# Fewer idle products ahead of four steps of TensorE

## The chip, the cores and the metric

The kernel runs on the 8 cores of one Trainium2 chip. Each core computes one image of a batch of 8 from its own copy of the weights; no core waits for another. The time is that of the slowest core, in microseconds of the device. Three runs of the kernel before took 204.65, 205.54 and 207.97 us: median 205.54 us.

## The reference

An image is x of 192 channels by 32 x 32 pixels. Two layers follow each other, each added to its input:

```
x = x + swin(gn(x))        # layer 0
x = x + channel(gn(x))     # layer 1
gn(v):    mean and variance over groups of 6 channels and all pixels; (v - m) / sqrt(var + 1e-5)
swin(v):  roll by 4 pixels, windows of 8 x 8, layernorm over channels, q/k/v, 8 heads of softmax attention,
          projection, roll back, + v, layernorm, 192 -> 768 -> gelu -> 192
channel(v): layernorm over channels, 1x1 to q,k,v, 3x3 per channel, q and k normalised over pixels,
          relu(q k^T * temperature) per head over channels, pooled and 3x3/5x5/7x7 paths of v, 1x1 out
```

The change touches only the beginning of each layer: the group norm (one statistic for 6 channels, so a sum across partitions), and the path from the normalised image to tokens, their layernorm, and back to channels.

## The kernel before

Channels lie on partitions: X0 holds 128 of them, X1 the other 64, 1024 pixels each. TensorE (PE) does every product, every transpose and the sums across partitions. Each engine runs its own list of steps, written out by hand (PE_STEPS, ACT_STEPS, DVE_STEPS), and semaphores tie them together. PSUM is eight banks in a ring; `claim` waits for the bank that a step is to write.

The steps in their order on PE, with the names used below:

- **Idle products.** Ahead of the first group sums PE multiplies a tile of ones (`filler`, 128x512, set by VectorE at 0.9 us) FILLERS times (line 894). Ahead of some later steps `claim` multiplies the identity by itself, 128x128, as often as the table KEEP_CLOCK says (lines 586 to 593). Nobody reads the results. An idle product in fp32 has two records in the trace.
- **Group sums** ("gn", h for layer h): four products of 2 columns. VectorE (DVE) has made the statistics `gst` ahead of it, and after it makes mean and variance (L1273 to L1279); GpSimd (POOL) makes the scales `grs`, `gnb` (L507, L509).
- ScalarE (ACT) and DVE then write the normalised, rolled image `g` (L996, L1440), half 0 and then half 1. ACT has the upper parts of the q and k weights (`wq`, `wk`, L1015) ahead of that in its list and the wv and w1 weights (`wv`, `w1s`) behind it.
- **First transposes** ("in", h): half h of `g` to tokens, 8 transposes (L644, L647). DVE takes the layernorm statistics of the tokens (L1294 to L1288), POOL the scales, and ACT writes `nrm` (L996), two blocks at a time.
- **Folds** ("fold", ...): products of one column that carry shifts of the layernorms into biases.
- **Back to channels** ("bk", h): 8 transposes of `nrm` (L658). ACT copies upper parts (`up`, `both`, L999) and DVE the lower parts (`low`, `both`, L1315).
- **q and k** of half 0: four steps of five products of 512 columns, each waiting for the lower parts and for the split weights (`wk` by DVE, L1303). DVE then writes `kT` (L1357) and splits `wv` (L1303).

PE's order at the start is: idle products, sums, idle products, in 0, fold v, fold k, 2 idle products, in 1, idle products, bk 0, idle products, fold q, fold w1, then the q and k steps of half 0. While these run, POOL makes 36 diagonals `diag_v` (L526) in one go; they are wanted only in layer 1, from 132 us on.

At the other end of layer 0 stand the last folds ("fold", "wl", 1), idle products, the second group sums ("gn", 1), ten idle products, and the transposes of layer 1 ("in2", 0).

Of the kernel before, what the change touches and what calls it, by code (L numbers as in the profile page):

```python
# [79 lines left out]

LOWER_AT = 2

KEEP_CLOCK = {("fold", "q"): 8, ("in", 0, 0): 20, ("in", 1, 0): 2, ("bk", 0, 0): 12,
              ("fold", "q"): 4, ("gn", 1): 10, ("in2", 0, 0): 10,
              ("bkl", 0, 0): 5, ("proj", Q0, 0): 6, ("proj", VT, 0): 8}
FILLERS = 12
FOLD_WL = (range(0, 2), range(2, 5))
EDGES_LATE = 8

# [118 lines left out]
def swin_and_channel_attention(nc, x, first_in, wqkv_in_d, w1_in_d, wl_in_d, late_in, wp1_in, pool_in, up_in, chmask_in, y):  # L208
    ctx = ExitStack()
    with ctx:  # L210
# [370 lines left out]
        def _(pe):  # L581
            def mm(dst, lhsT, rhs, start=True, stop=True):
                return pe.matmul(dst, lhsT, rhs, start=start, stop=stop, skip_group_check=True)  # L583

            def claim(use):


                bank = ps.claim(pe, use)
                for _ in range(KEEP_CLOCK.get(use, 0)):
                    mm(bank[:, 0:128], ident, ident)  # L590
# [347 lines left out]
            pe.wait_ge(s_filler, 1)  # L938
            for _ in range(FILLERS):
                mm(ps.bank(("gn", 0))[:, :], filler[:, 0:128], filler[:, :])  # L940
# [816 lines left out]
```

## Time and profile before

| | |
|---|---|
| median of 3 runs | 205.54 us (204.65 to 207.97) |
| the profiled execution | 205.07 us; its slowest core spans 203.3 us |
| spans of the eight cores | 203.3, 203.3, 203.1, 200.6, 200.5, 200.6, 200.0, 201.0 us |
| mean granted clock of TensorE | 0.974, 0.974, 0.973, 0.983, 0.983, 0.983, 0.988, 0.983 |
| busy on the slowest core | PE 92%, DVE 76%, ACT 53%, POOL 50% |
| chain that ended last, by engine | PE 47%, DVE 26%, ACT 9%, issue 8% |

A span runs from a core's first to its last instruction; 1.8 us of the execution lie around it. A busy share counts idle products as work like any other. "Granted clock" is the share of full speed (1.00 is 2.4 GHz, 0.50 is 1.2 GHz) that TensorE was given. In a timeline each line is a run of like instructions: its start, the time until its last ends, engine, line, output<-inputs, and the number of records; in brackets stands idle time ahead of it and what ended that. Ends of products are modelled, so neighbouring lines overlap a little; the time a group takes is best read as the distance of its start to the start of the next.

### The profile page before, as it was taken

How to read it: one execution, taken by the hardware profiler on the slowest of the kernel's cores; microseconds unless marked ns; L12 is line 12 of the kernel's file. 1: busy time of each engine (PE TensorE's matmuls, PEld its weight loads, DVE VectorE, ACT ScalarE, POOL GpSimd, SP SyncE). 2: the span in 40 equal slices, each digit the busy share in tenths (PEclk: the TensorE clock that was granted, in tenths of full speed). 3: DMA queues.
4: the chain of work that ended last, by engine and by line, in shares of the span. 5: the costliest groups of instructions: out<-in, count | busy, mean ns of one | idle time of the engine just before them, and what ended most of it. 6: DMA issues, size and time to landing. Idle time of an engine off the chain costs nothing.

```text
span 203.3 us, 3656 instructions; the slowest of 8 cores (200.0 to 203.3 us)
## 1 busy us (share of the span) xinstructions
PE 186.7 (92%) x1331; PEld 145.4 (72%) x1331; DVE 154.1 (76%) x347; ACT 108.5 (53%) x219; POOL 101.0 (50%) x154
## 2 busy tenths in 40 slices
PE   7999999998999999999999798999998799998490
PEld 3469998886999888687797586877776588754120
DVE  0616632799999786988955749999999999765952
ACT  2037744335757739252002662798899976876000
POOL 8001499900045330004922890029999898959600
PEclk9999696999999999999999999999999999999969
DMA  5999000000000000000000000000005980000004
GB/s 134 261 321 283 23 2 0 5 0 3 3 3 0 3 0 0 0 5 0 0 0 0 3 0 0 3 0 2 0 0 120 202 169 0 2 0 0 0 0 158
DMA packets 2468, 8.67 MB, mean 43 GB/s; under 512 B 361, under 2 KB 510, under 8 KB 2450
## 3 DMA queue, kind: packets, MB, share of 16 engines
q1 hardware_dynamic: 2450, 8.43, 16.0%
q8 instruction: 11, 0.18, 0.4%
q14 instruction: 7, 0.06, 0.1%
HBM read 5.17 MB, written 0.79 MB: 29 GB/s over the span
## 4 chain that ended last, share of the span: by engine, by line
PE 47%; DVE 26%; ACT 9%; issue 8%; POOL 3%; DMA 3%; SPq 1%; DVEq 0%; ACTq 0%; POOLq 0%
PE bank L583 44%; DMA v_edges<-v_upper 3%; DVE scores L1365 3%; DVE mx L1363 2%; DVE hid_lower L1399 2%; POOL image L567 2%; DVE kT L1357 1%; PE bank L866 1%; DVE wls L1303 1%; DVE wv L1303 1%; DVE V L436 1%; DVE hid_upper L1397 1%; POOL rs L516 1%; DVE w1s L1303 1%; PE bank L644 1%
## 5 line engine op out<-in xcount | busy, mean ns | idle before, releaser
L583 PE MATMUL bank<-first_constants 128*128 128x128 f32 x154 | 20.1, 286 | 0.0
L583 PEld LDWEIGHTS bank<-first_constants 128*128 128x128 f32 x154 | 18.7, 199 | 0.2
L516 POOL TENSOR_TENSOR rs<-ve,neg_half 128x2 f32<-128x2 f32 x12 | 8.4, 696 | 18.7 <-DVE ve L1287 18.2
L567 POOL TENSOR_TENSOR image<-image,h 128x512 f32<-128x512 f32 x8 | 10.2, 1288 | 13.7 <-ACT h L1163 13.7
L1529 DVE SCALAR_TENSOR_TENSOR bank<-vt_padded,first_constants,bank 128x512 f32<-128x512 f32 x23 | 15.6, 746 | 0.0
L574 POOL TENSOR_TENSOR hp_tail<-hp_tail,h 128x512 f32<-128x512 f32 x10 | 13.5, 1353 | 3.3 <-ACT h L1192 2.2
L574 POOL TENSOR_TENSOR hp_tail<-hp_tail,hp 128x512 f32<-128x512 f32 x11 | 14.4, 1307 | 1.6
L583 PE MATMUL bank<-v_edges,diag_hp_edges 128*128 128x512 f32 x48 | 14.5, 431 | 0.0
L583 PE MATMUL bank<-filler 128*128 128x512 f32 x24 | 12.4, 681 | 1.5 <-DVE filler L1423 1.5
L526 POOL TENSOR_TENSOR diag_v<-first_constants,tap_weights 128x128 fp32r<-128x128 f32 x36 | 13.3, 409 | 0.0
L1080 ACT ACTIVATE hid<-bank,bias 128x512 f32<-128x512 f32 x12 | 7.9, 687 | 6.8 <-PE bank L583 6.8
L1508 DVE SCALAR_TENSOR_TENSOR image<-raw,first_constants,image 128x512 f32<-128x512 f32 x16 | 11.1, 760 | 0.0
L583 PEld LDWEIGHTS bank<-filler 128*128 128x128 f32 x24 | 5.2, 222 | 7.8 <-issue 6.4
L567 POOL TENSOR_TENSOR image<-image,hp 128x512 f32<-128x512 f32 x8 | 10.2, 1287 | 0.0
L583 PEld LDWEIGHTS bank<-v_edges,diag_hp_edges 128*128 128x128 f32 x48 | 8.4, 190 | 2.3 <-issue 0.8
L539 POOL CAST w_upper<-late_constants 128x768 fp32r<-128x768 f32 x1 | 0.8, 824 | 18.3 <-PE bank L583 18.3
L996 ACT ACTIVATE h<-X,gnb,grs 128x512 f32<-128x512 f32 x2 | 1.5, 806 | 15.0 <-POOL gnb L509 15.0
L1508 DVE SCALAR_TENSOR_TENSOR bank<-raw,first_constants,bank 128x512 f32<-128x512 f32 x14 | 9.4, 746 | 0.0
L549 POOL MEMSET raw_vt_upper<- 128x612 f32 x1 | 0.6, 617 | 17.6 <-DVE hid_upper L1397 17.6
L583 PE MATMUL bank<-both,w1s 128*128 128x512 f32 x24 | 9.3, 390 | 0.0
L583 PE MATMUL bank<-raw_v_upper,diag_v 128*128 128x512 f32 x36 | 8.9, 406 | 0.0
L507 POOL TENSOR_TENSOR grs<-gve,neg_half 128x2 f32<-128x2 f32 x2 | 1.5, 754 | 14.9 <-DVE gve L1279 14.9
(287 smaller groups left out, 556.1 us busy)
## 6 DMA issues: line engine op xcount, KB each, us to landing
late_constants<-in_late SPq DMA_DIRECT2D x1, 996.0 KB
w_in<-in_w SPq DMA_DIRECT2D x1, 768.0 KB, 11.3
wqkv_in<-in_wqkv SPq DMA_DIRECT2D x1, 704.0 KB, 9.1
wl_in<-in_wl SPq DMA_DIRECT2D x1, 640.0 KB, 14.9
v_edges<-v_upper SPq DMA_DIRECT2D x2, 315.0 KB, 5.5
v_edges<-v_lower SPq DMA_DIRECT2D x2, 315.0 KB, 6.1
v_edges<-v_upper SPq DMA_DIRECT2D x2, 288.0 KB, 3.7
v_edges<-v_lower SPq DMA_DIRECT2D x2, 288.0 KB, 5.6
```

The costliest lines, as they stand in the source:

```text
L516: chain.done(gp.tensor_tensor(rs[:, h, own], ve[:, h, own], neg_half[:, own], ALU.pow))
L526: gp.tensor_tensor(dst[:, part, k, :], one, w.broadcast_to(list(one.shape)), ALU.mult).then_inc(done, 1)
L567: gp.tensor_tensor(dst, dst, image(products[n % RING]), ALU.add).then_inc(taps_kq, 1)
L574: gp.tensor_tensor(acc, products[0] if n == 1 else acc, products[n % RING], ALU.add).then_inc(products_added, 1)
L583: return pe.matmul(dst, lhsT, rhs, start=start, stop=stop, skip_group_check=True)
L1080: act.activation(hid[:, n % GELU_RING, :], ps.wait_full(act, step)[:, :], ACT.Gelu, bias=bias[:, 4 + m:5 + m]).then_inc(ps.freed(step), 1)
L1303: dve.scalar_tensor_tensor(dst[:, 2 * kt + 1, :], src[:, kt, :], gamma[:, kt:kt + 1], dst[:, 2 * kt, :].bitcast(F32), ALU.mult, ALU.subtra ...
L1363: chain.done(dve.tensor_reduce(mx[:, h, r, :], bank, AX_X, ALU.max))
L1365: dve.tensor_tensor(sp[:, h, r, :].rearrange("p (a k) -> p a k", k=WT), bank, mx[:, h, r, :].unsqueeze(2).broadcast_to([128, NWIN, WT]), A ...
L1399: dve.tensor_tensor(hidl[:, h, m, :], own, hidu[:, h, m, :].bitcast(F32), ALU.subtract).then_inc(hidl_ready, 1)
L1508: op = dve.scalar_tensor_tensor(dst, pix, vec[:, col:col + 1], acc, ALU.mult, ALU.add)
L1529: op = dve.scalar_tensor_tensor(dst, pix, w, acc, ALU.mult, ALU.add)
```

## The change

Four numbers change. The table is a Python dict in which the key ("fold", "q") stood twice, as 8 and as 4; the later one counts, so 4 idle products stood ahead of the fold of q.

```
-KEEP_CLOCK = {("fold", "q"): 8, ("in", 0, 0): 20, ("in", 1, 0): 2, ("bk", 0, 0): 12,
-              ("fold", "q"): 4, ("gn", 1): 10, ("in2", 0, 0): 10,
+KEEP_CLOCK = {("in", 0, 0): 11, ("in", 1, 0): 2, ("bk", 0, 0): 5, ("gn", 1): 6, ("in2", 0, 0): 10,
               ("bkl", 0, 0): 5, ("proj", Q0, 0): 6, ("proj", VT, 0): 8}
-FILLERS = 12
+FILLERS = 6
```

In TensorE's list, from its start to the first transposes (`filler` is the tile of ones, `gst` the statistics; `first_constants` alone is the identity by itself, an idle product; `g` is the normalised image). Before:

```order
L583 MATMUL bank<-filler 128x512 x12
L583 MATMUL bank<-gst,first_constants 128x2 x4
L583 MATMUL bank<-first_constants 128x128 x20
L644 MATMUL bank<-first_constants,g 128x128 x4
L647 MATMUL bank<-first_constants,g 128x64 x4
```

And of the change (its lines have numbers one lower):

```order
L582 MATMUL bank<-filler 128x512 x6
L582 MATMUL bank<-gst,first_constants 128x2 x4
L582 MATMUL bank<-first_constants 128x128 x11
L643 MATMUL bank<-first_constants,g 128x128 x4
L646 MATMUL bank<-first_constants,g 128x64 x4
```

Six of the wide products and nine of the narrow ones are gone; nothing else stands in another place.

Further on in TensorE's list, from the second first-transposes to the first column of the fold of q (`nrm` is the normalised tokens, `wqkv_in` the loaded weights). Before:

```order
L647 MATMUL bank<-first_constants,g 128x64 x4
L583 MATMUL bank<-first_constants 128x128 x12
L658 MATMUL bank<-first_constants,nrm 128x128 x2
L658 MATMUL bank<-first_constants,nrm 64x128 x2
L658 MATMUL bank<-first_constants,nrm 128x128 x2
L658 MATMUL bank<-first_constants,nrm 64x128 x2
L583 MATMUL bank<-first_constants 128x128 x4
L583 MATMUL bank<-first_constants,wqkv_in 128x1
```

And of the change:

```order
L646 MATMUL bank<-first_constants,g 128x64 x4
L582 MATMUL bank<-first_constants 128x128 x5
L657 MATMUL bank<-first_constants,nrm 128x128 x2
L657 MATMUL bank<-first_constants,nrm 64x128 x2
L657 MATMUL bank<-first_constants,nrm 128x128 x2
L657 MATMUL bank<-first_constants,nrm 64x128 x2
L582 MATMUL bank<-first_constants,wqkv_in 128x1
```

Seven are gone ahead of the transposes back to channels, and all four behind them.

## Rows read from the trace of the kernel before

**Rows 1.** The page's head: span, instructions, and the spans of all cores.

```profile
span 203.3 us, 3656 instructions; the slowest of 8 cores (200.0 to 203.3 us)
```

**Rows 2.** Timeline of TensorE on core 1: start us, us, engine, line, operands, records.

```profile
1.46 12.40 PE L583 MATMUL bank<-filler 128*128 128x512 f32 x24 [1.46 <-DVE filler L1423]
13.69 0.95 PE L583 MATMUL bank<-gst,first_constants 128*128 128x2 f32 x8
14.50 4.71 PE L583 MATMUL bank<-first_constants 128*128 128x128 f32 x40
19.05 0.60 PE L644 MATMUL bank<-first_constants,g 128*128 128x128 f32 x4
...
22.29 1.06 PE L644 MATMUL bank<-first_constants,g 128*128 128x128 f32 x4
...
23.89 3.77 PE L583 MATMUL bank<-first_constants 128*128 128x128 f32 x24
27.50 1.04 PE L658 MATMUL bank<-first_constants,nrm 128*128 128x128 f32 x8
28.38 1.06 PE L583 MATMUL bank<-first_constants 128*128 128x128 f32 x8
...
31.42 0.71 PE L583 MATMUL bank<-up,wq 128*128 128x512 f32 x2
```

**Rows 3.** Timeline of VectorE on core 1.

```profile
9.54 0.16 DVE L1266 TENSOR_TENSOR gst<-gst,gsq 128x2 f32<-128x2 f32 x1
...
29.84 0.75 DVE L1315 TENSOR_TENSOR both<-bank,both 64x256 fp32r<-64x256 f32 x2
...
36.81 1.41 DVE L1357 TENSOR_SCALAR kT<-bank,bias 128x512 f32<-128x512 f32 x2 [4.75 <-PE bank L583]
```

**Rows 4.** Timeline of ScalarE on core 1.

```profile
11.61 0.91 ACT L1015 ACTIVATE wq<-wqkv_in,gammas 128x256 fp32r<-128x256 f32 x2 [9.38 <-DMA wqkv_in<-in_wqkv]
12.42 0.89 ACT L1015 ACTIVATE wk<-wqkv_in,first_constants 128x256 fp32r<-128x256 f32 x2
16.70 2.63 ACT L996 ACTIVATE g<-X,gnb,grs 128x448 f32<-128x448 f32 x6 [3.38 <-POOL gnb L509]
...
19.93 1.75 ACT L1015 ACTIVATE w1s<-w_in,first_constants 128x768 fp32r<-128x768 f32 x2
...
23.24 0.91 ACT L996 ACTIVATE nrm<-bank,nb,rs 128x192 f32<-128x192 f32 x2 [0.17 <-POOL nb L519]
```

**Rows 5.** The page's DMA issues: KB each, us from issue to landing.

```profile
w_in<-in_w SPq DMA_DIRECT2D x1, 768.0 KB, 11.3
```

**Rows 6.** Stretches of core 1: us, PE, PEld, DVE, ACT, POOL busy (records), PEclk, DMA, GB/s.

```profile
22.25:25.66 3.41, 3.41 (x18) 2.96 (x17) 1.93 (x13) 2.50 (x6) 1.55 (x3) 0.50 0.01 2
...
32.49:35.90 3.41, 3.41 (x10) 2.64 (x9) 0.00 (x0) 0.69 (x1) 3.41 (x10) 0.50 0.00 0
```

**Rows 7.** A stretch of core 3: its four q and k steps.

```profile
32.11:36.76 4.65, 4.65 (x22) 3.80 (x22) 1.63 (x5) 1.15 (x3) 4.65 (x13) 1.00 0.00 0
```

**Rows 8.** Timeline of GpSimd on core 1.

```profile
26.99 13.29 POOL L526 TENSOR_TENSOR diag_v<-first_constants,tap_weights 128x128 fp32r<-128x128 f32 x36
```

**Rows 9.** Tile wv on core 1: ns min/median/max, first and last start us.

```profile
L1303 DVE SCALAR_TENSOR_TENSOR wv<-wqkv_in,first_constants,wv x2: 407/1344/2282, 38.2 to 40.4; 128x192 fp32r<-128x192 f32 x2
```

**Rows 10.** Tile wk on core 1.

```profile
L1303 DVE SCALAR_TENSOR_TENSOR wk<-wqkv_in,first_constants,wk x2: 615/624/633, 30.6 to 31.2; 128x256 fp32r<-128x256 f32 x2
```

**Rows 11.** Timeline of TensorE on core 1 around the second group sums.

```profile
103.47 2.48 PE L583 MATMUL bank<-first_constants 128*128 128x128 f32 x20
105.79 0.95 PE L583 MATMUL bank<-gst,first_constants 128*128 128x2 f32 x8
106.60 2.48 PE L583 MATMUL bank<-first_constants 128*128 128x128 f32 x20
109.53 0.63 PE L644 MATMUL bank<-first_constants,h 128*128 128x128 f32 x4 [0.45 <-ACT h L996]
```

**Rows 12.** Timeline of VectorE on core 1 at that place.

```profile
104.92 0.16 DVE L1266 TENSOR_TENSOR gst<-gst,gsq 128x2 f32<-128x2 f32 x1
```

## The prediction

> **What bounds the kernel now.** I read the page's head first, then the chain of work that ended last, then the timelines of the engines at the places of the change, then the granted clock in stretches, and last two single tiles. The head gives a span of 203.3 us on the slowest core, core 1, while others end at 200.0 [rows 1]. The profiled execution took 205.07 us, so 1.8 us lie around the span; the median of the runs, 205.54, is 0.5 above it. The chain runs on TensorE without a break from 1.46 to the first kT at 36.81, and from there mostly on VectorE. So what TensorE does before 36.81 sets the end, if nothing else takes its place. A busy TensorE proves nothing here, since idle products count as work: the reader is to see in the timelines when the work behind each of them was ready.
>
> - Group sums: the statistics are done at 9.54 + 0.16 = 9.70 [rows 3], the sums start at 13.69 [rows 2]. Wide idle products fill the 4.0 us between.
> - First transposes, half 0: ScalarE starts the image at 16.70 and needs some 1.15 of its 2.63 us for half 0 [rows 4], so about 17.85; the transposes start at 19.05 [rows 2].
> - Back to channels: the last half of the tokens is written at 23.24 + 0.91 = 24.15 [rows 4]; the transposes start at 27.50, behind 24 records of idle products [rows 2].
> - The q steps: the lower parts are ready at 29.84 + 0.75 = 30.59 [rows 3]; the first q product starts at 31.42 [rows 2].
> - Second group sums: statistics at 105.08 [rows 12], sums at 105.79 [rows 11].
>
> At every one of the places the work was ready before the idle products were through. Removing them therefore shortens the chain, until the next wait shows.
>
> **The sum, on core 1's own time.**
>
> 1. *Six wide idle products less.* The 24 records take 12.40 us [rows 2]. The 12 kept end at 7.7 if all are alike, and at 9.7 if each kept one is twice as slow as each removed one. The statistics come at 9.70, so they set the time either way. Sums then run 9.75 to 10.56 instead of 13.69 to 14.50: 3.9 us earlier, and TensorE may idle ahead of them.
> 2. *The image.* From the sums' start to ScalarE's start of the image it was 16.70 - 13.69 = 3.0, so it could start at 12.75. But ahead of it ScalarE makes wq and wk from weights that land at 11.61, until 13.31 [rows 4]. This is the wait that comes next. The image starts at 13.35, 3.35 earlier, and half 0 is there at 14.5.
> 3. *Nine idle products less.* 40 records took 19.05 - 14.50 = 4.55, or 0.114 each [rows 2]. The 22 left take 2.5 and end at 13.1, hidden; at half clock, 0.213 each (below), 4.7, to 15.3. So the transposes start at 14.5 to 15.3 instead of 19.05. I take 14.6, 4.45 earlier: a clock that falls part of the way through is still covered.
> 4. *Up to the second transposes' end* nothing is changed: 23.89 - 19.05 = 4.84, of which the last part ran at half clock already, from 22.25 [rows 6]. New end 19.4. The gain stays 4.45.
> 5. *Seven idle products less.* The 24 records took 27.50 - 23.89 = 3.61, partly at half clock: in the 3.41 us to 25.66, which begin with the transposes, 18 records are seen [rows 6]. Of the 3.61, 1.77 lie before 25.66 and 1.84 behind it, where 16 records fit at 0.114; the 8 others make 0.22 each. Ten records take 1.1 or 2.2, so to 20.5 or 21.6. The tokens: the image ends on ScalarE at 16.0, then come wv (0.8) and w1s (1.75) [rows 4], to 18.5; w1s's load is 11.3 us in flight [rows 5], issued right behind the one that landed at 11.61, so it is there by about 14. Then two pieces of nrm at 0.91, the second held by GpSimd's scales as before: 20.3. They start between 20.5 and 21.6 instead of 27.50; I take 21.2, 6.3 earlier.
> 6. *No idle products ahead of the fold of q.* The four gave 29.27 - 28.38 = 0.9 us. But the q products wait for the lower parts, which came 30.59 - 28.40 = 2.2 behind the end of the transposes, and the first q product 3.0 behind it [rows 2, 3]. So 0.8 is gained, and VectorE's lower parts are what is late next. q starts at 24.3 instead of 31.42: 7.1 earlier, less if the transposes themselves run at half clock (0.9).
> 7. *The clock in the q and k steps.* Before, 3.41 us of them ran at 0.50 [rows 6]; core 3 was spared and took 4.65 us for the four [rows 7]. Core 1 took 31.42 to 37.70, 6.28, so the slow stretch costs 1.6. It began after folds of one column on a TensorE that was not idle a moment, and these folds remain. So I expect one such stretch here too, on the core that ends last. Bounds: 1.6 back, if none comes, to 1.7 more, if there are two. With 0.4 off for the half-clock transposes of point 6, kT starts at 30.1 instead of 36.81: 6.7 earlier.
> 8. *wv on VectorE.* GpSimd's 36 diagonals run 26.99 to 40.28 [rows 8]. VectorE's first wv piece, started at 38.2, took 2282 ns, to 40.5, just behind the end of the run; the other, after the run, took 407 [rows 9]. The wk pieces, early in the run, took 0.62 each, with a third more elements than wv's [rows 10]. So an operation on two tiles of SBUF slips in early in the run but waits for its end when it comes in the last two or three microseconds. In the changed kernel the run starts 26.99 - 23.89 = 3.1 behind the second transposes, at 22.5, and ends at 35.8; wv comes 1.4 behind kT's start, at 31.5, two microseconds ahead of the bad zone. 2282 + 407 ns become 1.2 us: 1.5 gained. Everything behind it is VectorE's chain, which moves as a whole.
> 9. *Four idle products less ahead of the second sums.* Eight records of 0.116 would give 0.9, but the statistics are ready only 0.7 ahead of the sums: 0.65 gained.
>
> Sum for core 1: 6.7 + 1.5 + 0.65 = 8.9 us.
>
> **But the time is the slowest core's.** The quick cores had neither the slow stretch in q and k [rows 7] nor the long wv, and ended up to 3.3 us sooner [rows 1]. They gain at the start as well, by points 1 to 6 and 9, but from a shorter time, and each can meet a slow stretch anew: what they win is about 5 to 6 us. The last of eight then ends near 195.4, not at 194.4; I take 7.9 off. 205.07 - 7.9 = 197.2 us.
>
> **Two rules against the change.** The first: TensorE's clock fell to 0.50 here with the engine busy throughout [rows 6], behind products of one column. The Trainium skill, page "TensorE: Matmul & The Clock Gate", section "Why this matters for your kernels", advises to keep TensorE busy without pauses between bursts, as a paused one falls back to half clock. By that rule the idle stretches that this change opens, ahead of the sums and from 13.1 to 14.5, are the danger: it gives the rival "half clock throughout" below, 202 instead of 197.2. The second: the wait of wv was 2.28 us, several of GpSimd's 0.37 us pieces long [rows 8, 9]. The Trainium skill, page "SBUF — State Buffer", section "SBUF: two separate sides", has whoever starts first hold the shared ports for one instruction, the other being blocked so long; by that a two-tile operation loses some 0.4 us at most wherever it falls, and the rival "GpSimd holds wk" is out. wv's row speaks against it.
>
> **The rivals.**
>
> - *One slow stretch more than I count*, at the start or at the second sums. There TensorE would run 20 records at 0.22 instead of 0.114, 4.4 us instead of 2.48, with 0.45 of slack behind them [rows 11], and slower transposes: 1.5 to 2. Fewer dense products stand there now, which speaks for it; that the clock held at both sums before speaks against it. 197.2 + 1.8 = 199.0.
> - *Half clock throughout*, from the sums to the k steps. 22 records at 0.213, 10.6 to 15.3; from first to second transposes 3.24 us [rows 2] and some 1.0 more, to 19.5; second transposes 1.6, to 21.1; ten records 2.2, to 23.3; back to channels 1.8, to 25.1; the wait 2.2, to 27.3; q and k at 1.9 times core 3's 4.65, 8.8: done at 36.1, or 34.5 if the clock returns on the way, instead of 37.70. wv then meets the end of GpSimd's run again. Gain with point 9: 2.2 to 3.9, so 201.2 to 202.9. If loads of weights halve too, the 16 and 20 records of one column at 0.11 cost 1.8 and 2.2 more, and no gain is left. Against it: idle products and transposes at half clock brought the clock back at 25.66 [rows 6].
> - *GpSimd holds wk.* This is the one that ends slower. If a two-tile operation is held for the rest of the run wherever it meets it, wk, wanted at 23.5, waits until 35.8 and is split at 36.5. TensorE has idled meanwhile and runs the two k steps at half clock, 4.3 us: kT at 40.9, 4.1 later than before. wv, now behind the run, gives 1.5 back and point 9 0.65: 2.0 slower, 207.0, and 210 with slow stretches later on. It is slower than before as soon as the hold lasts beyond 10 us. For it: wv was held to the end of the run [rows 9]. Against it: wk met the run before as well, 3.6 us into it, and took 0.62 a piece [rows 8, 10].
> - *No gain*: something that no view shows holds the q steps at 31. I found nothing that could: 205.
> - *The change does less than it says*: the doubled key is counted as the 4 that applied, and the lists of both kernels show the counts. I leave it out.
>
> **Chances.** The forecast, with the slow stretches that I count or one less: 0.62. One more: 0.24. Half clock throughout: 0.08, of it 0.05 within 2%. GpSimd holds wk: 0.03, of it 0.02 slower by over 2%. No gain: 0.03. The range: without any slow stretch 197.2 - 1.6, and 0.8 for the spread of the cores, is 194.8; at the top it takes in the second case and ends at the better edge of the third, 201.0. Two percent, about what a measurement of this kernel can tell from no change, is 4.1 us, so the border is 201.4. Faster: 0.62 + 0.24 + 0.03 = 0.89; same 0.05 + 0.01 + 0.03 = 0.09; slower 0.02.
>
> **What would show it.** Sums at about 9.8 and first transposes at 14.5, on ScalarE's heels: points 1 to 3. Back to channels at about 21, the first q product at 24.3 and kT at about 30. The wv pieces together 1.2 us. Second sums 0.05 behind their statistics. Wrong would be: a granted clock of 0.50 over more than two stretches before kT; a q product that starts much more than 2.2 behind the transposes; a two-tile VectorE operation of over a microsecond beside the diagonals.

## The result: 202.66 us, a third of the gain that was forecast

| | before | changed |
|---|---|---|
| median of 4 runs (of the kernel before one more than above) | 205.21 us (204.65 to 207.97) | 202.66 us (202.09 to 202.76) |
| ratio | | 0.988 [0.984, 0.992] |
| profiled execution, slowest core's span | 205.07, 203.3 us | 202.7, 200.9 us (core 4) |
| mean granted clock on that core | 0.974 | 0.949 |

The change makes the kernel faster by 1.2%, which is less than the 2% that counts as a difference here. 197.2 us was forecast, with 194.8 to 201.0 as the range: the result lies outside it. Some executions of a kernel, and three of f2's four below, are over 1.5% longer than its quickest or have one die slower at a lower clock: medians take in all runs, ratios leave these out.

Core 4 is the slowest core of the changed kernel, as core 1 was before; the changed kernel's lines have numbers one lower than in [rows 1 to 12].

The first view is that of the cores of the changed kernel: the span and the mean granted clock of each.

```profile
core 1: 200.7 us, clock 0.948
...
core 4: 200.9 us, clock 0.949
...
core 7: 194.2 us, clock 0.974
```

Seven cores span 197.9 to 200.9 us, and one, core 7, 194.2: what the prediction had for a core that gets the whole gain. So the question is what core 7 was spared. TensorE's timeline on core 4 answers to [rows 2]:

```profile
1.46 8.19 PE L582 MATMUL bank<-filler 128*128 128x512 f32 x12 [1.46 <-DVE filler L1422]
9.48 1.02 PE L582 MATMUL bank<-gst,first_constants 128*128 128x2 f32 x8
10.37 2.70 PE L582 MATMUL bank<-first_constants 128*128 128x128 f32 x22
15.02 0.66 PE L643 MATMUL bank<-first_constants,g 128*128 128x128 f32 x4 [1.95 <-ACT g L995]
...
17.33 0.57 PE L582 MATMUL bank<-first_constants,wqkv_in 128*128 128x1 f32 x2
...
20.79 2.50 PE L582 MATMUL bank<-first_constants 128*128 128x128 f32 x10
23.08 1.56 PE L657 MATMUL bank<-first_constants,nrm 128*128 128x128 f32 x8
...
26.83 0.70 PE L582 MATMUL bank<-up,wq 128*128 128x512 f32 x2
...
37.78 0.74 PE L582 MATMUL bank<-wv,up 128*128 128x192 f32 x2 [1.70 <-DVE wv L1302]
```

The sums come 4.2 us earlier, the first transposes 4.0, the transposes back to channels 4.4, the q products 4.6. And then there is a wait that was 0.17 us on core 1 of the kernel before: TensorE idles 1.70 us for wv. The DMA that brings the q, k and v weights and ScalarE's start of the image answer to [rows 4]:

```profile
12.28 0.91 ACT L1014 ACTIVATE wq<-wqkv_in,gammas 128x256 fp32r<-128x256 f32 x2 [10.03 <-DMA wqkv_in<-in_wqkv]
13.09 0.89 ACT L1014 ACTIVATE wk<-wqkv_in,first_constants 128x256 fp32r<-128x256 f32 x2
13.88 2.61 ACT L995 ACTIVATE g<-X,gnb,grs 128x448 f32<-128x448 f32 x6
```

The wait is seen best on VectorE. Its timeline on core 4, then the same steps on core 7:

```profile
28.07 0.18 DVE L1329 TENSOR_SCALAR bias<-bias 128x2 f32<-128x2 f32 x1
32.21 1.41 DVE L1356 TENSOR_SCALAR kT<-bank,bias 128x512 f32<-128x512 f32 x2 [3.96 <-PE bank L582]
...
33.60 4.13 DVE L1302 SCALAR_TENSOR_TENSOR wv<-wqkv_in,first_constants,wv 128x192 fp32r<-128x192 f32 x2
```

```profile
25.39 0.18 DVE L1329 TENSOR_SCALAR bias<-bias 128x2 f32<-128x2 f32 x1
28.07 1.41 DVE L1356 TENSOR_SCALAR kT<-bank,bias 128x512 f32<-128x512 f32 x2 [2.50 <-PE bank L582]
...
29.46 1.07 DVE L1302 SCALAR_TENSOR_TENSOR wv<-wqkv_in,first_constants,wv 128x192 fp32r<-128x192 f32 x2
```

4.13 us for the two pieces on core 4, 1.07 on core 7. The view of the tile wv on core 4 (ns, least, median and most) answers to [rows 9], GpSimd's timeline to [rows 8]:

```profile
L1302 DVE SCALAR_TENSOR_TENSOR wv<-wqkv_in,first_constants,wv x2: 406/2102/3797, 33.6 to 37.3; 128x192 fp32r<-128x192 f32 x2
```

```profile
23.88 13.30 POOL L525 TENSOR_TENSOR diag_v<-first_constants,tap_weights 128x128 fp32r<-128x128 f32 x36
```

The first piece was issued at 33.60, 9.7 us into GpSimd's run, and was through at 37.40, just behind the run's end at 37.18. This is called a hold below. It came on every core but core 7 (3.8 to 5.5 us for the piece); in the kernel before, on three (2.3 to 2.6 us). From the first kT to the second, the held cores took 13.8 to 15.5 us, core 7 10.77; before, the held cores took 12.3 to 12.6, the others 10.8.

The second thing is the clock. The stretches of half clock on core 4 up to 50 us (columns as in [rows 6]):

```profile
17.31:24.14 6.83, 6.83 (x33) 6.31 (x33) 3.27 (x21) 3.87 (x8) 3.64 (x9) 0.50 0.35 109
27.55:30.96 3.41, 3.41 (x9) 2.65 (x9) 0.67 (x3) 1.11 (x3) 3.41 (x10) 0.50 0.00 0
37.79:41.20 3.41, 3.41 (x13) 3.22 (x14) 3.31 (x7) 0.91 (x3) 0.00 (x0) 0.50 0.00 0
```

13.7 us against 6.8 before [rows 6]. The first is twice as long; the third begins right after TensorE idled for wv.

At the second group sums all went as reckoned: the sums start 0.22 us behind the start of the statistics' last step, where it was 0.87 [rows 11, 12].

```profile
102.46 0.16 DVE L1265 TENSOR_TENSOR gst<-gst,gsq 128x2 f32<-128x2 f32 x1
```

```profile
102.68 1.05 PE L582 MATMUL bank<-gst,first_constants 128*128 128x2 f32 x8
```

**The balance**, core 4 against the forecast for core 1 (span 203.3 - 8.9 = 194.4 us): kT 2.1 us late (32.21 for 30.1); first kT to second 3.0 late (13.8 for 10.8); from there to the second statistics 0.6 late (56.5 us, 55.8 before); the second sums, to their end, 0.1 late (1.27 us from the statistics' start, 1.82 before, so 0.55 won for the 0.65 forecast); from there to the end 0.6 late (97.1 us, 96.5 before). Sum 6.4, to 200.8. The hold of wv is the largest item: from the end of wv to the second kT VectorE took 8.3 us on core 4, as on core 1 before, so the 3.0 lies in wv.

### The profile page after: what moved, and what is told of

Same layout as the page of the kernel before. It is cut to its first block, busy times and chain, and to the rows that moved or that the text cites. A ratio compares the mean times of both kernels' runs of the same rounds, so it can differ in the third digit from the quotient of the medians.

```text
span 200.9 us, 3536 instructions; the slowest of 8 cores (194.2 to 200.9 us)
## 1 busy us (share of the span) xinstructions
PE 182.0 (91%) x1271; PEld 141.5 (70%) x1271; DVE 156.4 (78%) x347; ACT 108.1 (54%) x219; POOL 101.1 (50%) x154
## 4 chain that ended last, share of the span: by engine, by line
PE 43%; DVE 23%; ACT 11%; issue 8%; DMA 8%; POOL 3%; SPq 2%; DVEq 0%; ACTq 0%; POOLq 0%
PE bank L582 38%; DMA wqkv_in<-in_wqkv 5%; DMA v_edges<-v_upper 3%; DVE wv L1302 2%; DVE hid_lower L1398 2%; POOL image L566 2%; DVE wls L1302 1%; PE bank L865 1%; DVE scores L1364 1%; DVE mx L1362 1%; DVE hid_upper L1396 1%; PE bank L643 1%; POOL rs L515 1%; DVE w1s L1302 1%; DVE bst L1385 1%
## 5 line engine op out<-in xcount | busy, mean ns | idle before, releaser
L566 POOL TENSOR_TENSOR image<-image,h 128x512 f32<-128x512 f32 x8 | 10.2, 1294 | 13.7 <-ACT h L1162 13.7
L1528 DVE SCALAR_TENSOR_TENSOR bank<-vt_padded,first_constants,bank 128x512 f32<-128x512 f32 x23 | 15.5, 741 | 0.0
L582 PE MATMUL bank<-first_constants 128*128 128x128 f32 x106 | 15.3, 300 | 0.0
L582 PEld LDWEIGHTS bank<-first_constants 128*128 128x128 f32 x106 | 13.9, 210 | 0.2
L525 POOL TENSOR_TENSOR diag_v<-first_constants,tap_weights 128x128 fp32r<-128x128 f32 x36 | 13.3, 409 | 0.0
L566 POOL TENSOR_TENSOR image<-image,hp 128x512 f32<-128x512 f32 x8 | 10.2, 1290 | 0.0
L582 PE MATMUL bank<-filler 128*128 128x512 f32 x12 | 8.2, 852 | 1.5 <-DVE filler L1422 1.5
L1191 ACT ACTIVATE h<-vt_padded,first_constants 128x512 f32<-128x512 f32 x12 | 8.7, 730 | 0.1
L1398 DVE TENSOR_TENSOR hid_lower<-hid,hid_upper 128x512 fp32r<-128x512 f32 x12 | 8.3, 693 | 0.4
```

Source lines behind the costliest of these rows:

```text
L525: gp.tensor_tensor(dst[:, part, k, :], one, w.broadcast_to(list(one.shape)), ALU.mult).then_inc(done, 1)
L566: gp.tensor_tensor(dst, dst, image(products[n % RING]), ALU.add).then_inc(taps_kq, 1)
L1191: act.activation(image(products[n % RING]), vtp[:, dy:dy + HR, dx:dx + W], ACT.Copy, scale=vec[:, col:col + 1]).then_inc(products_ready, 1)
L1398: dve.tensor_tensor(hidl[:, h, m, :], own, hidu[:, h, m, :].bitcast(F32), ALU.subtract).then_inc(hidl_ready, 1)
L1528: op = dve.scalar_tensor_tensor(dst, pix, w, acc, ALU.mult, ALU.add)
```

## The experiments

The lists of kernels below were each run on one chip, beside the kernel before. A ratio is to the kernel before on that chip, with its 95% interval; its median there was 206.68, 205.0, 204.7 and 204.91 us for the four lists, so times of different lists compare to about 1 us only. The expectations set theories against each other under letters; a letter behind a result names the one that the run bears out.

### Is it the hold of wv, and what ends it?

**e1: the wv split right behind the wk split.**

```
-DVE_STEPS: ... ("lower", "wk"), ("fold", "q"), ("qk", 0), ("fold", "w1", 0), ("lower", "wv"), ...
+DVE_STEPS: ... ("lower", "wk"), ("lower", "wv"), ("fold", "q"), ("qk", 0), ("fold", "w1", 0), ...
```

> The changed kernel, with VectorE's split of wv put right behind its split of wk (before it: the biases of q; kT and the bias of w1 stood between them). Theory A (the lost time is a hold of VectorE's wv split, which reads two SBUF tiles, by GpSimd's run of 36 diagonal products): in both traces the wk split, less than 4 us into that run, was never held (484 to 784 ns a piece), while the wv split, 6.5 us or more behind wk, was held to the end of the run on every core but one (3.8 to 5.5 us). So here the wv split takes 0.5 to 0.8 us a piece, TensorE finds wv ready when the k products end, kT0 to kT1 falls from 13.8-15.5 us to 10.8-11.5 us on every core, and the kernel takes 198.5 to 200.5 us. Theory B (the lost time is the half clock of TensorE in the stretch of q and k, and the hold only lies beside it): kT0 to kT1 stays at 12.5 us or more and the time at 202 to 203 us. If what decides the hold is that SOME two-input operation comes late in the run, nothing else of the kind is left in it, and A's numbers stand.

Measured: 198.98 us, ratio 0.965 [0.955, 0.975]. The wv pieces took 0.55 us each (tile wv on core 1):

```profile
L1302 DVE SCALAR_TENSOR_TENSOR wv<-wqkv_in,first_constants,wv x2: 549/550/550, 27.2 to 27.6; 128x192 fp32r<-128x192 f32 x2
```

First kT to second took 10.8 us on all eight cores. Theory A. Ahead of kT six cores were at half clock for 10.2 us in all, no less than in the changed kernel (10.2 us on four cores, 3.4 to 6.8 on the others), so that is not what cost these 3.7 us.

**e2: the same move on the kernel before.**

> The kernel before, with the same move of the wv split right behind the wk split. Theory A: the hold there was shorter (2.3 to 2.6 us on cores 0 to 2, none on cores 3 to 7), so the gain is at most 1.5 us on the cores that were held and nothing on the others, which ended 1 us or so earlier: 203.5 to 204.8 us against 205.2. If A holds for both kernels, the changed kernel with the move is 4 to 5 us faster than this one, which is about the gain that the prediction had for fewer idle products without the hold. Theory B: 205 us, and the changed kernel with the move stays within 2.5 us of it.

Measured: 204.93 us, ratio 0.995 [0.991, 1.000]. The time lies 0.1 us above A's band and cannot be told from B's 205. The kTs tell: the 12.3 to 12.6 us between them on the three cores that were held are 10.8 now, on all eight. With the hold out of both kernels, the fewer idle products are worth 204.93 - 198.98 = 5.95 us, where 2.55 were measured with it. That is more than the 4 to 5 that A had, and well over the 2.5 that B allowed.

**e3: the diagonals behind wv.**

```
             gp.wait_ge(s_tapw, 4)
+            gp.wait_ge(s_split, split_at("wv"))
             diagonals(dv[:, :, 0], V_DWV, 9, s_dv)
```

> The changed kernel, with GpSimd's 36 diagonal products made to wait until VectorE has split wv; the order on VectorE is the changed kernel's. Theory A: without the run beside it the wv split takes 0.4 us a piece (407 ns was measured with GpSimd silent), the k products lead to v without a stop, kT0 to kT1 is 10.8 to 11.3 us and the time 198.5 to 200.5 us, unless w1's split at 45 us, now beside the run's end, is held in its turn (1.02 us a piece without a hold), which nothing on TensorE needs before the first hidden layer. Theory B: 202 to 203 us, as kT0 to kT1 stays at 12.5 us or more.

Measured: 199.75 us, 0.972 [0.963, 0.980]. wv was free, at 0.42 us a piece. But the later run met the next operation of this kind. GpSimd's timeline and the tile w1s on core 1:

```profile
31.98 12.93 POOL L525 TENSOR_TENSOR diag_v<-first_constants,tap_weights 128x128 fp32r<-128x128 f32 x36 [10.22 <-DVE wv L1303]
```

```profile
L1303 DVE SCALAR_TENSOR_TENSOR w1s<-w_in,first_constants,w1s x2: 1004/2220/3435, 42.3 to 45.6; 128x768 fp32r<-128x768 f32 x2
```

The first w1 piece was held 2.4 us, until the run ended at 44.9, and so on all eight cores. The hold is not wv's own.

**e4: a gap behind each diagonal.** Each of the 36 waits on the semaphore of the one before.

```
+                        if done is s_dv and (part or k or tile_col == V_DWVT):
+                            gp.wait_ge(done, (18 if tile_col == V_DWVT else 0) + 2 * k + part)
```

> The changed kernel, with each of GpSimd's 36 diagonal products waiting on the semaphore of the one before it, so that no two of them overlap. In the traces they start every 0.37 us, and the held wv split ends with the last. Theory A1 (what holds VectorE is that the products follow each other without a gap, so that GpSimd never gives the way to memory back): the gaps let VectorE in, the wv split takes 0.5 to 1.0 us a piece, and the time is 198.5 to 200.5 us. Theory A2 (VectorE's operation is refused as long as GpSimd has work of this kind in its queue, gap or not): the run grows to 14 to 18 us, the wv split is held to its end, kT0 to kT1 is longer than 14 us and the time 203 to 207 us. Theory B: 202 to 203 us in either case.

Measured: 198.40 us, 0.964 [0.956, 0.972]. The run on core 1 grew from 13.3 to 17.3 us, and wv, at its old place in the middle of it, was free:

```profile
22.48 17.34 POOL L527 TENSOR_TENSOR diag_v<-first_constants,tap_weights 128x128 fp32r<-128x128 f32 x36
```

```profile
L1304 DVE SCALAR_TENSOR_TENSOR wv<-wqkv_in,first_constants,wv x2: 408/482/556, 32.0 to 32.3; 128x192 fp32r<-128x192 f32 x2
```

The outcome is A1's, and A2 falls: with one diagonal every 0.48 us, 0.08 of it idle, in place of one every 0.37 without a pause, wv isn't held. Whether it is the gap itself that frees it is not shown (see the table below).

### Why is wk never held?

The wk split meets the same run and passes, and so does wv on core 7. In e1 wv passed too. What these have in common is that VectorE had worked on SBUF shortly before, or that the run had only just begun. Three kernels, all with the changed kernel's order, add one product to VectorE's list whose result nobody reads:

```
 qk step, ahead of kT, once the first k bank is full:
+    dve.tensor_tensor(filler[:, 0:128], filler[:, 128:256], filler[:, 256:384], ALU.mult)   # h1: two tiles
+    dve.tensor_scalar(filler[:, 0:128], filler[:, 128:256], 2.0, None, ALU.mult)            # h3: one tile
 ahead of the wk split:
+    dve.tensor_tensor(filler[:, 0:128], filler[:, 128:256], filler[:, 256:384], ALU.mult)   # h2
```

> The changed kernel in its own order, with one more product of two SBUF tiles (128 x 128, its result not used) on VectorE, issued as the first k bank is there, just ahead of kT: some 8 us into GpSimd's run, 4 to 5 us behind the wk split and 1.4 us ahead of the wv split. It asks why the wk split is never held and the wv split is. Theory L (a two-tile operation is held once VectorE has had none for some 5 us of the run; it passes while they follow each other closely): the added product comes in after 4 to 5 us and passes (0.3 to 0.7 us), the wv split 1.4 us behind it passes too (0.5 to 0.8 us a piece), kT0 to kT1 is 11 us and the time 198.8 to 200.5 us. Theory P (what counts is the place in the run: whoever comes later than some 6 us into it is held to its end): the added product itself is held from 32 us to the run's end, kT and wv behind it come 0.5 us later than the hold let them before, and the time is 202.5 to 204 us. If the added product passes and the wv split is still held, both fall, and it is the kind or the size of the operation.

Measured: 198.46 us, 0.971 [0.961, 0.980]: an operation more, and 4.2 us less. VectorE on core 1:

```profile
27.41 0.18 DVE L1329 TENSOR_SCALAR bias<-bias 128x2 f32<-128x2 f32 x1
31.55 0.46 DVE L1358 TENSOR_TENSOR filler<-filler 128x128 f32<-128x128 f32 x1 [3.96 <-PE bank L582]
...
33.31 1.07 DVE L1302 SCALAR_TENSOR_TENSOR wv<-wqkv_in,first_constants,wv 128x192 fp32r<-128x192 f32 x2
```

The added product, 8.3 us into the run and 4.0 behind the last such operation, is not held, and wv behind it is not either, on any core. By place in the run (theory P) both would be held.

> Control for the added product: the changed kernel with the same product of two SBUF tiles (128 x 128) on VectorE, but issued just ahead of the wk split instead of just ahead of kT. Theory L (the wv split is held because VectorE had no two-tile operation for 5 us and more before it): the time without one, from the wk split to the wv split, is as long as in the changed kernel, so the wv split is held to the end of GpSimd's run (3.5 to 5 us) and the time is 202.3 to 203.6 us. Theory N (any operation more on VectorE is enough, as it only shifts how the two engines meet): the wv split passes and the time is 198.3 to 200 us.

Measured: 202.45 us, 0.989 [0.980, 0.997], as the changed kernel. Six cores held wv to the run's end. VectorE on core 1:

```profile
27.04 0.18 DVE L1329 TENSOR_SCALAR bias<-bias 128x2 f32<-128x2 f32 x1
...
32.42 4.97 DVE L1302 SCALAR_TENSOR_TENSOR wv<-wqkv_in,first_constants,wv 128x192 fp32r<-128x192 f32 x2
```

So it isn't that any operation more will do: this one came too early.

> Second control: at the place ahead of kT, where the product of two SBUF tiles freed the wv split, a product of one SBUF tile (128 x 128) with a constant instead. Theory L2 (only operations that read two tiles of SBUF take part in the hold): the wv split is held as in the changed kernel, 3.3 to 5 us, and the time is 202.4 to 203.6 us. Theory L1 (any operation of VectorE that reads SBUF counts): it passes, and the time is 198.3 to 200 us, as with the two-tile product.

Measured: 198.24 us, 0.965 [0.957, 0.973]. One tile is enough (L1); L2 falls. VectorE on core 1:

```profile
25.18 0.18 DVE L1329 TENSOR_SCALAR bias<-bias 128x2 f32<-128x2 f32 x1
29.48 0.23 DVE L1358 TENSOR_SCALAR filler<-filler 128x128 f32<-128x128 f32 x1 [4.13 <-PE bank L582]
...
31.02 1.08 DVE L1302 SCALAR_TENSOR_TENSOR wv<-wqkv_in,first_constants,wv 128x192 fp32r<-128x192 f32 x2
```

Call quiet time the time from the end of VectorE's last operation within SBUF (reading and writing no bank; `bias<-bias` or the added product) to the wv split, for e3 to the w1 split. Read from the same rows of every core, with the number of diagonals that GpSimd began in it:

| kernel | cores held: quiet time, diagonals | cores passed: quiet time, diagonals |
|---|---|---|
| before | 3: 5.97 to 6.15 us, 16 or 17 | 5: 4.36 to 4.55 us, 12 |
| changed | 7: 5.30 to 5.58 us, 15 | 1: 3.89 us, 11 |
| h2 | 6: 4.96 to 5.30 us, 14 | 2: 3.85 and 3.87 us, 10 |
| e3 (w1) | 8: 10.46 to 10.48 us, 29 | none |
| h1, h3 | none | 16: 1.30 to 1.32 us, 3 or 4 |
| e4 (gaps) | none | 8: 5.37 to 5.59 us, 12 |

Where there are no gaps, the quiet time sorts the cores without exception. But e4's cores were quiet as long as the changed kernel's, core 1 from the end of this step to wv at 31.98, and passed:

```profile
26.23 0.18 DVE L1331 TENSOR_SCALAR bias<-bias 128x2 f32<-128x2 f32 x1
```

Either the gaps freed them, or what counts is the number of diagonals: that alone sorts all six rows, since e4's slower run began only 12. No run parts these two. Other operations within SBUF fit either reading. The added products of h1 and h3 passed after at most 4.18 us and 11 diagonals. The wk split of the kernel before passed on five cores 5.10 to 5.27 us behind VectorE's last such operation, but only 4.17 to 4.34 us of that, 12 or 13 diagonals, lay inside GpSimd's run: quiet ahead of the run doesn't count.

kT, and the bias step just ahead of wv, which read a bank, do not break the quiet. Also open is whether the wk split or the tiny bias step that ends 0.3 us behind it is the operation to count from.

### What does each part of the change bring, and what does the clock take?

Here the early wv split of e1 keeps the hold out. f1, f2 and f3 each set one part of the change back; f4 goes further than the change. Theory T is that an idle product costs its time, theory C that it gives some of it back in clock. e1's own figures: 198.98 us, 0.965; median of the core spans of all its runs 194.6 us.

**f1: FILLERS 6 -> 12.**

> The changed kernel with the wv split behind the wk split (so that no hold lies over the comparison; 198.98 us, first image transposes at 13.6 to 14.8 us, q products at 23.8 to 26.4 us), and 12 instead of 6 idle products ahead of the first group sums. Theory T (an idle product costs the time that it takes on the path, at the clock of its stretch): the sums begin at 13.7 us instead of 9.3 to 10.5, the first transposes at 17.5 to 18, all behind them 3.4 us later: 202.0 to 202.8 us. Theory C (idle products give the later steps a better clock, and taking them away gives part of the gain back): the clock is at full speed through more of the stretch from the transposes to q, one of the two or three half-clock stretches there goes, and the time is 1 to 2 us less than T's: 200.5 to 201.7 us.

Measured: 202.94 us, 0.986 [0.978, 0.994]; median core 197.4. The sums came at 13.3 to 14.8 us, and four cores had one half-clock stretch less than most had in e1. The time is 0.1 above T's band: the first part is worth 4.0 us in the time, 2.8 on the median core.

**f2: ("in", 0, 0) 11 -> 20.**

> The changed kernel with the wv split behind the wk split (198.98 us), and 20 instead of 11 idle products ahead of the first image transposes. In that kernel 11 of them end 0.65 us before the image is there. Theory T: nine more at 0.25 us are 2.2 us, of which 0.65 us fall in the wait: the first transposes come 1.6 us later and the time is 200.3 to 201.0 us. Theory C: they keep TensorE at full clock in the next stretch, the two half-clock stretches that began at 16 to 17 us become one, which gives back some 1.5 us by q: 198.6 to 199.8 us.

Measured: 200.73 us, but from 196.04 to 203.58, too uneven for a ratio; the median core was 193.2 us, 1.4 better than e1's. In the profiled execution the first transposes came 0.65 us later than in e1 on the median core (T had 1.6). Up to kT four cores had one half-clock stretch or none and four had two, 6.8 us in all; in e1 six had 10.2 us. Core 0 (stretches, columns as in [rows 6]):

```profile
9.00:23.19 14.19, 14.13 (x124) 13.58 (x124) 10.00 (x49) 11.73 (x28) 6.07 (x15) 1.00 0.73 229
23.19:26.60 3.41, 3.41 (x9) 2.63 (x9) 2.00 (x6) 1.62 (x4) 3.41 (x9) 0.50 0.01 2
```

q began there at 22.96 us; in e1 no core had it before 23.8. On the median core q came 1.5 us earlier (24.2 for 25.8). Theory C for the typical core. But the time is the slowest core's: in this execution core 5 was at half clock from 47.0 to 57.2 us, among the scores, and spanned 199.7 us, while in the quickest one, of 196.04, no core spanned more than 194.3. What the second part does to the time stays open.

**f3: ("bk", 0, 0) 5 -> 12, ("fold", "q") 0 -> 4.**

> The changed kernel with the wv split behind the wk split (198.98 us), and 12 instead of 5 idle products ahead of the second transposes (to channels) and 4 instead of none ahead of the fold of q. Core 7 of that kernel ran 5 of them at half clock in 2.50 us, and they ended just as the transposes began, 2.2 us after ScalarE's last normalised tokens. Theory T: seven more at 0.25 to 0.50 us and four more at 0.25 to 0.50 us all lie on the path: q comes 2.7 to 5.5 us later and the time is 201.7 to 204.5 us. Theory C: with 12 and 4 the clock is back at full speed by q as in the kernel before, where the way from the first transposes to q took 12.4 us on core 1 against 11.6 us here on core 7 and 10.2 us on core 4: 199.5 to 201.0 us.

Measured: 203.17 us, 0.987 [0.981, 0.994]; median core 196.9, 2.3 worse. The time lies in T's band, but the trace doesn't bear out its step: q came at 25.6 to 27.8 us, in the mean 1.6 us later than in e1 and not 2.7 to 5.5, as part of the way was at full clock again (C). In the profiled execution core 5, at half clock from 49.7 to 60.0 us, spanned 200.9 us, the next core 198.0. Neither theory holds whole.

**f4: ("bk", 0, 0) 5 -> 0.**

> The changed kernel with the wv split behind the wk split (198.98 us), and no idle product at all ahead of the second transposes (to channels). Theory T: the 5 that are left took 2.50 us at half clock and ended when the transposes began, 2.2 us after ScalarE had the tokens ready; without them the transposes begin 1.2 to 2.2 us earlier, and the time is 197.0 to 197.9 us. Theory C: TensorE then idles ahead of the transposes, the half clock reaches further into q and k (24 to 31 us), whose products take 0.63 us instead of 0.40 us, and what was gained is given back: 198.7 to 200.0 us.

Measured: 198.62 us, 0.968 [0.963, 0.973]: as e1, and 0.1 below C's band. The transposes back to channels came at 18.4 to 20.1 us instead of 20.4 to 22.5, but four cores then ran at half clock without a break. Core 7:

```profile
17.77:28.01 10.24, 10.20 (x43) 8.87 (x42) 5.95 (x22) 6.74 (x18) 8.35 (x22) 0.50 0.21 63
```

On it q came 5.9 us behind these transposes, 3.9 in e1. Given back, as C says.

**Candidates.** g1 is e1 with e4's gaps and 20 ahead of the first transposes; g2 moves ("fold", "w1", 0) behind the q and k steps of half 0 in TensorE's list; g3 moves ("fold", "v") and ("fold", "k") behind ("in", 1) as well, on TensorE and VectorE; k1 is g1 with none ahead of the second transposes.

> The changed kernel with the wv split behind the wk split, each diagonal product waiting for the one before it, and 20 instead of 11 idle products ahead of the first image transposes. Where only the last stood beside the early wv split, the profiled execution had cores 0, 4 and 6 with one half-clock stretch or none by q, q at 22.9 to 23.1 us, spans of 191.2 to 192.5 us, and the median core was 192.7 us against 194.9 us with 11; but two cores fell to half clock again between 47 and 57 us and the slowest took 199.7 us. Theory C (the nine products ahead of the transposes pay for themselves in clock): most cores have one half-clock stretch before q, spans of 191 to 195 us, and the time is 196.0 to 198.5 us where none falls again at 47 us. Theory T (an idle product costs its time): 199.5 to 200.5 us.

Measured: 198.33 us, 0.966 [0.958, 0.975]; median core 193.5. That is C's band, at its upper end: the typical core gains 1 us, but four cores had two half-clock stretches ahead of kT, the slowest among them, and the time is e1's.

> The kernel with gaps, early wv split and 20 idle products ahead of the first transposes, and the first half of the fold of w1 (12 records of one column, 1.1 to 1.35 us by their weight loads at half clock) moved from ahead of the q products to behind the k products. Theory T: q starts 0.7 to 1.3 us earlier (ScalarE's and VectorE's token parts are ready 1.3 to 2.0 us ahead of q now), the fold lies in the wait ahead of the scores, and the time is 0.7 to 1.2 us less than with it ahead of q. Rival W: q only waits for the token parts instead and nothing is won, or the later columns of it delay the next transposes by as much: no difference over 0.3 us.

Measured: 200.64 us, 0.978 [0.969, 0.986], 2.3 us slower than g1. Rival W, and worse: q came 3.2 us behind the transposes back to channels as on g1's quickest cores, since it now waited 1.41 us for VectorE's lower parts, and the moved columns put off the next transposes by 1.3 us.

> As the kernel before in this list (gaps, early wv split, 20 idle products, fold of w1 behind the k products), with the folds of v and k (16 records of one column, 1.8 us) moved from between the transposes of the two image halves to behind the second of them, where TensorE waits for normalised tokens. Theory T: the transposes of the second half come 1.5 us earlier, VectorE has all its token sums earlier, but the first half's tokens set the second transposes, so q gains only what the 5 idle products there no longer cost: 0 to 0.7 us. Rival C: TensorE has less dense work in the stretch at 16 to 19 us and the half clock comes back: 1 to 2 us lost. Rival S: the folds now lie between ScalarE's ready tokens and the second transposes: 0.5 to 1.0 us lost.

Measured: 200.17 us, 0.976 [0.967, 0.985]: no difference to g2 that this can tell.

> Candidate: gaps between the diagonal products, wv split behind the wk split, 20 idle products ahead of the first transposes and none ahead of the second (11 and 5 in the changed kernel). With 20 and 5, four cores of the profiled execution had one half-clock stretch before q's end and spans of 191.7 to 194.2 us, the other four two and 193.3 to 196.6 us. With 11 and none, the second transposes came 2.0 to 3.5 us sooner, but six cores were at half clock for 6.8 to 13.7 us from 16 us to the end of q and k. Theory T (the two edits act apart): the second transposes come 1.2 us sooner than with 20 and 5, and the clock is no worse: 196.5 to 197.8 us. Theory C (without the idle products the engine falls to half clock through q and k whatever stood ahead of the first transposes): 198.0 to 199.5 us.

Measured: 198.48 us, 0.961 [0.947, 0.976]. C: five cores were at half clock for 10.2 us without a break, from 18.5 us or later.

**The best** are e1, e4, f4, g1, h1, h3 and k1, 198.2 to 199.0 us. They beat the kernel before by 3 to 4% and the changed kernel by about 4 us, and cannot be told apart. All have in common that wv isn't held. The simplest is e1, which moves one name in a list.

## Why the prediction was wrong, point by point

*Points 1 to 3, right.* Sums at 9.48 for 9.75, on the statistics' heels. The image was held by ScalarE's wq and wk, as written; on core 4 their weights landed 0.67 us later than on core 1 before, hence 13.88 for 13.35 and transposes at 15.02 for 14.6.

*Points 4 to 6, right in kind, too short by 2.1 us.* From first transposes to the ones back to channels core 4 took 8.06 us for the 6.6 written, and from there to q 3.75 for 3.1. The term that was mis-sized is the clock. I gave this way the one half-clock stretch that the kernel before had; there were two in a row, 17.31 to 24.14. The folds in it ran at 0.43 us a pair of records instead of 0.22, and the ten records of idle products took 2.50 us. This was the rival "one slow stretch more": four of the eight cores, core 4 among them, were at half clock for 10.2 us ahead of kT, for the 6.8 that I counted. f2 points to where it came from: with the nine idle products ahead of the first transposes put back, the typical core won 1.4 us. I had costed their removal as pure gain, "still covered".

*Point 7, near.* From q to kT 5.4 us for 5.8, with one stretch at half clock.

*Point 8 is the step that failed.* It took wv out of reach: "two microseconds ahead of the bad zone". The last two or three microseconds of the run are not what holds wv: here it was issued with 3.6 to 5.3 us of the run left and held on seven cores, and in h1 it passed on eight with 3.5 to 3.8 left. The rule that I drew from wv's and wk's rows [rows 9, 10], early passes and late waits, fitted them, but what tells them apart is how long VectorE had been quiet inside the run, or how many diagonals had begun meanwhile. The quiet was 6.14 us before wv on the core that I read [rows 9] and 5.35 here, both on the held side. The held piece waits for the end of the run from wherever it starts. All of TensorE's way to kT became shorter by 4.6 us, but the run's end came only 3.1 us earlier (37.18 for 40.28), so the wait grew from 2.28 to 3.80 us: part of what the change gained was turned into this wait. 1.5 us were to be gained and 1.5 were lost; 3.0 us are missing. e1, e4, h1 and h3 take the hold away in different ways and give 3.7 to 4.4 us back in the medians. That is more than core 4's 3.0. Other cores lost up to 4.7 between the kTs; the profiled executions of the changed kernel and of e1, 202.7 and 199.78 us, differ by 2.9. What the rest of the medians' difference is stays open.

The trace of before allowed both readings. VectorE on core 1, held, and on core 3, which passed:

```profile
31.89 0.18 DVE L1330 TENSOR_SCALAR bias<-bias 128x2 f32<-128x2 f32 x1
38.21 2.61 DVE L1303 SCALAR_TENSOR_TENSOR wv<-wqkv_in,first_constants,wv 128x192 fp32r<-128x192 f32 x2
```

```profile
32.73 0.18 DVE L1330 TENSOR_SCALAR bias<-bias 128x2 f32<-128x2 f32 x1
37.29 0.94 DVE L1303 SCALAR_TENSOR_TENSOR wv<-wqkv_in,first_constants,wv 128x192 fp32r<-128x192 f32 x2
```

Its five cores that passed issued wv with 3.2 to 3.4 us of the run left, its three that were held with 2.1 to 2.4; but the first had been quiet for 4.4 to 4.6 us and the second for 6.0 and more. I named one of the two, took it for the rule, and gave a longer hold no chance of its own. "Half clock throughout" let wv meet the end of the run again, at no more than the price of before; the only rival with a longer hold put it on wk.

*Point 9, right.* The sums start 0.65 us closer to their statistics, as forecast, and end 0.55 closer.

*The allowance for the slowest core* was 1.0 us. It stood for slow stretches that fall on some cores and not on others. Core 7, with one of them and no hold, spanned 194.2; for a hold on seven cores of eight it had nothing.

Of the two rules set against the change, the one on the clock pointed the right way. The Trainium skill, page "TensorE: Matmul & The Clock Gate", section "Why this matters for your kernels", asks for TensorE to be kept busy between bursts. The trace agrees in kind: the way from the first transposes to q took 2.1 us more than I had for it, not the 4.8 of the rival built on that advice. The other is told below. Of the rivals, "GpSimd holds wk" had the right mechanism on the wrong tile: a hold to the run's end is what wv paid.

## What to carry to other kernels

When a step is moved earlier, ask which waits end at a fixed time and not at a fixed distance: a wait for the end of another engine's run swallows whatever is gained ahead of it. Where some cores were hit and some spared, write down every quantity that parts the two groups, and keep a rival for each. And a long run of one engine's instructions on SBUF is safer with gaps: 4 us more for GpSimd, which had them to spare, made the whole 4 us shorter (e4), be it by the gaps or by the wider spacing.

## What the runs showed of the hardware

- A run of 36 GpSimd products on SBUF, each started 0.37 us behind the last, held a VectorE operation with two inputs in SBUF until its last was through, 2.3 to 5.5 us for a piece, when VectorE had done nothing within SBUF for 4.96 us or more of the run (14 products or more begun). After 4.55 us or less (13 products or fewer) it passed, the first wv piece in 0.47 to 0.69 us for 0.41. With a semaphore's wait between the products it passed after 5.6 us too, in which 12 were begun. The Trainium skill, page "SBUF — State Buffer", section "SBUF: two separate sides", has the engine that starts first keep the shared ports for one instruction. The runs agree with it where there are gaps and where the quiet was short. In the 24 holds of the table the held piece took as long as six to fifteen products, and there the measurement decides. Why a short quiet lets VectorE in isn't known from these runs.
- Products of one column took 0.22 us a pair of records at full clock and 0.43 at half. The two weight loads of such a pair went the same way: 0.30 us at 16.85 and 0.55 at 17.69 on core 4 of the changed kernel.
- A half-clock stretch of 10.2 us between 47 and 60 us hit one core of eight in the profiled executions of f2 and of f3, and that core ended last, 2.6 and 2.9 us behind the next. Whether the falls before 30 us bring these on isn't shown. With eight cores, an edit that helps the typical core (by 1.1 us in g1) can leave the time where it was.
